# GpSimd makes the low halves of five weight chunks around the attention layer, by quarters between its powers; two roundings move ahead

## The diff under test

Of the eight chunks around the attention layer, GpSimd now makes `w_lo` for five (`G_L3G + 1`, `G_L3G + 3`, `G_L3F`, `G_L3F + 1`, `G_L3F + 3`), in quarters of 128 x 512, placed before and after its four powers. They count on a semaphore of their own, and whoever waits for a split chooses by the chunk. VectorE keeps the others. ScalarE rounds `G_L3F + 1` before the attention's turned values and `G_L3F + 3` before the turned middle rows. The loop of loads ends earlier and the rest is written out.

```diff
--- before.py
+++ after.py
@@ -57,6 +57,7 @@
 G_L3G = G_L2F + 64
 G_L3F = G_L3G + 4
 CHUNKS = G_L3F + 38
+POOLED = [G_L3G + 1, G_L3G + 3, G_L3F, G_L3F + 1, G_L3F + 3]
 
 
 class Pipe:
@@ -249,7 +250,11 @@
 
         def wait_split(engine, g, quarters=4, it=None):
 
-            engine.wait_ge(w_lo_ready, at(4 * g + quarters, 32, it))
+            if it is None and g in POOLED:
+                engine.wait_ge(sm("pool_split"), 4 * POOLED.index(g) + quarters)
+                return
+            others = g - sum(p < g for p in POOLED)
+            engine.wait_ge(w_lo_ready, at(4 * others + quarters, 32, it))
 
         def l0_bias_row(e):
 
@@ -323,10 +328,11 @@
 
             for g in range(2 * RAW_SLOTS):
                 load(g)
-            with sp.Fori(0, CHUNKS // RAW_SLOTS - 2) as it:
+            turns = (POOLED[0] - RAW_SLOTS) // RAW_SLOTS
+            with sp.Fori(0, turns) as it:
                 for g in range(2 * RAW_SLOTS, 3 * RAW_SLOTS):
                     load(g, it)
-            for g in range(CHUNKS // RAW_SLOTS * RAW_SLOTS, CHUNKS):
+            for g in range((2 + turns) * RAW_SLOTS, CHUNKS):
                 load(g)
             sp.wait_ge(sm("x_left"), 3)
             sp.dma_start(out[:, COL_HALVES[0]], X[:, COL_HALVES[0]]).then_inc(sm("out_written"), 16)
@@ -382,7 +388,23 @@
                 pool.partition_broadcast(bias_wide[:, s % WIDE_SLOTS], bias_row[:, part * D:(part + 1) * D],
                                          channels=P).then_inc(widened, 1)
 
+            def split_quarters(g, first, n):
+
+                for q in range(first, first + n):
+                    wait_rounded(pool, g, q // 2 * 2 + 2)
+                    pool.tensor_tensor(w_lo[:, g % SPLIT_SLOTS, q], raw[:, g % RAW_SLOTS, q],
+                                       w_hi[:, g % SPLIT_SLOTS, q].bitcast(F32), ALU.subtract).then_inc(sm("pool_split"), 1)
+
             for tag in NORMED[1:]:
+                if tag == "l3g":
+                    split_quarters(G_L3G + 1, 0, 4)
+                if tag == "l3g_mid":
+                    split_quarters(G_L3G + 3, 0, 4)
+                    split_quarters(G_L3F, 0, 4)
+                    split_quarters(G_L3F + 1, 0, 2)
+                if tag == "l3g_out":
+                    split_quarters(G_L3F + 1, 2, 2)
+                    split_quarters(G_L3F + 3, 0, 2)
                 inv_std(tag)
                 pipe = {"l0f": L0F, "l2f": L2F}.get(tag)
                 if pipe is not None:
@@ -395,6 +417,7 @@
                         widen(pipe, s)
                     pool.wait_ge(widened, pipe.widened + pipe.n - WIDE_SLOTS)
                     link(pool.memset(mhalf[:], -0.5))
+            split_quarters(G_L3F + 3, 2, 2)
 
         @block.scalar
         def _(act):
@@ -674,16 +697,16 @@
                 sm("l3g_v"), 1)
             exp_half(1)
             round_half(G_L3F, 2)
-            round_halves("l3g_aT", hT_hi[:, 0], "l3g_aThi")
             round_half(G_L3F + 1, 0)
             round_half(G_L3F + 1, 2)
+            round_halves("l3g_aT", hT_hi[:, 0], "l3g_aThi")
             round_half(G_L3F + 2, 0)
             round_half(G_L3F + 2, 2)
+            round_half(G_L3F + 3, 0)
+            round_half(G_L3F + 3, 2)
             round_halves("l3g_midT", XT, "l3g_midTs")
             act.wait_ge(sm("l3g_f1"), 1)
             act.activation(fT[0:32, :], ms[0:32, 0:P], ACT.Relu, bias=l3b1[:, 0:1]).then_inc(sm("l3g_f1s"), 1)
-            round_half(G_L3F + 3, 0)
-            round_half(G_L3F + 3, 2)
             round_x("l3f", True)
             pipeline(L3F, lambda: exp_logits("l3f", E8))
 
@@ -1517,9 +1540,7 @@
             dve.wait_ge(sm("rstd"), nth("rstd", "l3g"))
             dve.tensor_scalar(row[:, 7, 5:6], rstd[:, 1:2], DK ** -0.5, None, ALU.mult).then_inc(sm("q_scale"), 1)
             low_x("l3g")
-            split_chunk(G_L3G + 1)
             split_chunk(G_L3G + 2)
-            split_chunk(G_L3G + 3)
             for part in range(2):
                 dve.wait_ge(sm("l3g_kT"), part + 1)
                 dve.tensor_copy(scratch[:, 3 * D + part * 2 * P:3 * D + (part + 1) * 2 * P],
@@ -1549,9 +1570,7 @@
                 for js in [slice(0, 4)] if p == 0 else [slice(0, 2), slice(2, 4)]:
                     dve.tensor_tensor(weighed[:, js], sums[:, js, 0:DK], row[:, 3, hs][:, js].unsqueeze(2).broadcast_to(
                         [P, js.stop - js.start, DK]), ALU.mult).then_inc(sm("l3g_a"), 1)
-            split_part(G_L3F, 0, 1)
             low_halves("l3g_aThi", hT_hi[:, 0], hT_lo[:, 0], "l3g_aTlo")
-            split_part(G_L3F, 1, 1)
             for part, cols in enumerate(COL_HALVES):
                 if part == 0:
                     dve.wait_ge(sm("l3g_left"), 1)
@@ -1567,8 +1586,7 @@
             for cols in COL_HALVES:
                 times_rstd_plus(h[:, 1, cols], h[:, 1, cols], affine[:, 1, cols]).then_inc(sm("l3g_mid"), 1)
             link(dve.tensor_tensor(X[:], X[:], affine[:, 3], ALU.add))
-            split_part(G_L3F, 2, 2)
-            split_part(G_L3F + 1, 0, 1)
+            split_part(G_L3F + 2, 0, 2)
             dve.wait_ge(sm("l3g_mid"), 2)
             for part, cols in enumerate(COL_HALVES):
                 dve.wait_ge(sm("l3g_f2"), part + 1)
@@ -1581,11 +1599,8 @@
 
             statistics("l3f", X[:])
             centre_x()
-            split_part(G_L3F + 1, 1, 1)
             low_x("l3f")
-            split_part(G_L3F + 1, 2, 2)
-            split_part(G_L3F + 2, 0, 4)
-            split_part(G_L3F + 3, 0, 4)
+            split_part(G_L3F + 2, 2, 2)
 
             def route_l3():
                 dve.wait_ge(sm("rstd"), nth("rstd", "l3f"))
```

## The program it belongs to

```python
# layer 3, attention over the edges
q = (h @ Wq).reshape(n, H, DK); k = (h @ Wk).reshape(n, H, DK); v = (h @ Wv).reshape(n, H, DK)
e = einsum('ehd,ehd->eh', k[src], q[dst]) / sqrt(DK)
...                                   # softmax over the edges of each dst
a = segment_sum(attn[:, :, None] * v[src], dst, num_segments=n).reshape(n, DM)
x = _layernorm(h + a @ Wo, ln1_g, ln1_b)
f = relu(x @ W1 + b1) @ W2 + b2
return _layernorm(x + f, ln2_g, ln2_b)
# layer 3, experts
h = silu(einsum('td,ehd->teh', xf, w1)); eo = einsum('teh,edh->ted', h, w2)
routed = einsum('te,ted->td', comb, eo)
shared = silu(xf @ sg_gate.T) * (xf @ sg_up.T) @ sg_down.T
return routed + shared
```

## The kernel as it stood

| | |
|---|---|
| timed runs, us | 554.96, 555.47, 557.02 |
| median, us | 555.47 |
| span of the profiled execution, us | 553.4 |
| PE / DVE / ACT / POOL busy, share of the span | 97% / 90% / 77% / 18% |
| granted TensorE clock | full in all 40 slices |
| PE / DVE / POOL busy, 400 to 436 us (36 us) | 32.96 / 30.88 / 2.29 |
| PE / DVE / POOL busy, 449 to 553 us (104 us) | 101.47 / 92.83 / 0.00 |

### One profiled run, no edit

How to read it: one execution, slowest core, us unless ns; L and a number is a source line. 1 busy time by engine, 2 the same in 40 slices (tenths; PEclk the granted TensorE clock), 3 DMA queues, 4 the chain that set the end, 5 groups by cost and what they waited for, 6 DMA issues and landing times.

```text
span 553.4 us, 8558 instructions
## 1 busy us (share of the span) xinstructions
PE 539.3 (97%) x2812; PEld 447.5 (81%) x2812; DVE 499.2 (90%) x488; ACT 425.4 (77%) x442; POOL 98.8 (18%) x69
## 2 busy tenths in 40 slices
PE   7999999999899999999999999999999999999998
PEld 6787888888788887788888888888967778888887
DVE  5899999988788888999999999999898989989996
ACT  6687888874387879788888888888845297887883
POOL 2053340000000003344353354310000000000000
PEclk9999999999999999999999999999999999999999
DMA  7989999995269886889999999999990469999910
GB/s 296 410 311 425 419 400 359 359 343 210 82 245 347 313 310 229 330 327 343 360 355 348 364 355 339 364 364 338 339 369 40 163 256 389 340 371 349 338 73 20
DMA packets 27546, 170.08 MB, mean 307 GB/s; under 512 B 4777, under 2 KB 5162, under 8 KB 7547
## 3 DMA queue, kind: packets, MB, share of 16 engines
q1 hardware_dynamic: 25986, 166.72, 79.1%
q10 hardware_dynamic: 1536, 3.04, 2.0%
HBM read 169.49 MB, written 0.26 MB: 307 GB/s over the span
## 4 chain that ended last, share of the span: by engine, by line
PE 73%; issue 11%; DVE 9%; ACT 2%; POOL 0%; DVEq 0%; ACTq 0%; POOLq 0%
PE pre L711 30%; PE y L711 29%; PE tp L737 5%; DVE w_lo L1169 4%; PE pre L729 2%; PE y L729 2%; DVE w_lo L1176 1%; ACT w_hi L414 1%; PE tp L744 1%; PE wt L751 0%; PE wt L774 0%; PE pre L1056 0%; PE ms L764 0%; PE pre L933 0%; POOL rstd L358 0%
## 5 line engine op out<-in xcount | busy, mean ns | idle before, releaser
L1169 DVE TENSOR_TENSOR w_lo<-raw,w_hi 128x2048 fp32r<-128x2048 f32 x145 | 340.4, 2372 | 24.9 <-ACT w_hi L414 24.0
L414 ACT ACTIVATE w_hi<-raw 128x2048 fp32r<-128x2048 f32 x152 | 287.8, 1916 | 0.0
L487 ACT ACTIVATE hT_hi<-tp 128x512 fp32r<-128x512 f32 x66 | 39.5, 599 | 54.3 <-PE tp L737 54.2
L711 PE MATMUL pre<-w_hi,x_hi 128*128 128x512 f32 x292 | 79.3, 393 | 1.2 <-ACT x_hi L427 1.1
L711 PE MATMUL pre<-w_lo,x_hi 128*128 128x512 f32 x292 | 78.6, 391 | 0.3 <-DVE w_lo L1169 0.3
L711 PE MATMUL pre<-w_hi,x_lo 128*128 128x512 f32 x292 | 78.3, 390 | 0.0
L711 PE MATMUL y<-w_hi,hT_hi 128*128 128x512 f32 x252 | 73.9, 415 | 0.0
L711 PE MATMUL y<-w_lo,hT_hi 128*128 128x512 f32 x252 | 68.1, 392 | 0.0
L711 PE MATMUL y<-w_hi,hT_lo 128*128 128x512 f32 x252 | 67.7, 390 | 0.0
L711 PEld LDWEIGHTS pre<-w_hi,x_hi 128*128 128x128 f32 x292 | 54.0, 188 | 14.5 <-issue 3.0
L711 PEld LDWEIGHTS pre<-w_lo,x_hi 128*128 128x128 f32 x292 | 54.5, 188 | 12.5 <-DVE w_lo L1169 1.0
(11 more groups left out here) (340 smaller groups left out, 510.2 us busy)
## 6 DMA issues: line engine op xcount, KB each, us to landing
raw<-in_chunks SPq DMA_DIRECT2D x156, 1024.0 KB, 5.1
bias_wide<-in_L_ffn_b SPq DMA_DIRECT2D x4, 256.0 KB, 11.8
bias_wide<-in_L_ffn_b ACTq DMA_DIRECT2D x4, 256.0 KB, 6.2
side<-in_L_gnn_emb ACTq DMA_DIRECT2D x1, 512.0 KB, 6.4
affine<-in_L_ffn_W SPq DMA_DIRECT2D x1, 512.0 KB, 5.7
side<-in_L_ffn_W SPq DMA_DIRECT2D x1, 512.0 KB, 11.2
affine<-in_L_gnn_ln_g ACTq DMA_DIRECT2D x2, 256.0 KB, 5.8
affine<-in_L_gnn_ln_b ACTq DMA_DIRECT2D x2, 256.0 KB, 7.7
```

The source lines that it names most:

```text
L414: act.activation(w_hi[:, g % SPLIT_SLOTS], raw[:, g % RAW_SLOTS], ACT.Copy).then_inc(w_hi_ready, 4)
L487: act.activation(hT_hi[:, (s - 1) % 2], tp[:].rearrange("p (c n) -> p c n", n=P), ACT.Copy).then_inc(hT_hi_ready, 1)
L711: last = pe.matmul(dst, xs[:, k], ws[:, k], start=start and i == 0, stop=stop and i == len(passes) - 1, skip_group_check=seeded)
L1169: dve.tensor_tensor(w_lo[:, i], raw[:, g % RAW_SLOTS], w_hi[:, i].bitcast(F32), ALU.subtract).then_inc(w_lo_ready, 4)
```

## A guess before measuring

TensorE was taken to bound the stages around the attention layer, a chain of small steps the layer itself. From 555.5 us, less 0.7 gained, plus 2.2 for collisions with GpSimd, came 557.0 us, range 554.7 to 560.5.

## Timing with the edit

The kernel now needs 1.1% more time.

The kernel takes 563.33 us (median of 561.71, 563.26, 563.40 and 563.73) against 555.33 us (median of four runs, 554.96 to 557.02): the ratio is 1.0113, with an interval from 1.0085 to 1.0140, so it is 1.1% slower. The profiled execution is the one of 561.71 us; its span is 559.6 us, 6.2 us more than before.

What follows compares the result with a forecast made beforehand.

Steps and rivals of the forecast that it cites:

- The gain of at most 0.7 us: Around the attention layer: TensorE no longer waits 0.4 us for VectorE's copies and 0.3 us for a late expert-layer split.
- The two places: Attention layer's chain: centring at 402 us and two scalings at 426.39 us, exposed to GpSimd's quarters; about 2.2 us together.
- The price of a collision: Attention layer: up to 0.9 us per VectorE step meeting a quarter, estimated from a broadcast's 0.46 us; about 2.2 us together.
- The strongest other way: GpSimd around the attention layer: quarters costing a broadcast's 2.41 us overrun both later powers, giving about 561 us.

## Review

### Why the prediction was wrong

The prediction forecast 557.0 us (554.7 to 560.5), no change within half a per cent; measured were 563.33 us against 555.33, a ratio of 1.0113. The cause of the slowdown is that GpSimd's quarters hold VectorE's steps up at two places of the attention layer's chain, and that TensorE, idle meanwhile, drops its clock. With the quarters taken away from both places, and 16 of 20 still on GpSimd, the kernel takes as long as before (ratio 0.9993, interval 0.9976 to 1.0009); with only the second place cleared the ratio is 1.0034.

- **The gain of at most 0.7 us**, two waits of TensorE for VectorE, came out about as forecast. In the profiled execution with the change the attention scores come 0.5 us sooner after the products before them, and the program behind the layer is 0.4 us shorter. Little of the work taken from VectorE was on the path; with both places cleared VectorE is busy for 3.9 us less between 400 and 444 us and the time does not move.
- **The two places** where GpSimd's quarters would meet VectorE's chain were named rightly: the centring at 402 us and the scalings behind the second power.
- **The price of a collision, 0.46 to 0.9 us, one blocked step at each place and part of a second**, is the first of two steps that failed. It was scaled from a broadcast, which delays two VectorE splits by 0.46 us in all. An instruction that meets a quarter instead stands still for most of its 1.25 us, 0.9 to 1.1 us, and at both places both halves met one: the centring went from 0.61 to 2.44 us and the scalings from 0.88 to 2.81, so 3.8 us at two places instead of 2.2; the sum with X (0.69 to 1.75) and the split (1.23 to 2.11) followed. In the run with more warming transposes on TensorE, where it kept its clock, the next layer norm had to wait for that split: the product that it needs ended at 434.55 us, VectorE took it up at 435.61. With the scalings' operand moved to PSUM and GpSimd's program as it was, they took 0.87 us and the ratio fell to 1.0033. The Trainium skill, page "SBUF — State Buffer", section "Who interferes with whom", says that whoever issues first has the shared pair for the whole instruction and the other fully blocks; the traces agree, with 1.8 us more for two halves behind two quarters. By that rule and the measured quarter, the two places could cost up to 5 us (an estimate: four quarters of 1.25 us).
- **TensorE's clock** was no term of the sum, and this is the second step that failed. With the collisions at the 4.0 us that they cost on the path (measured with the clock held up), the sum would be 558.8 us, still in the range; the 2.6 us of the clock take it to 561.4 (estimates from these numbers). TensorE waited 1.42 and 0.84 us at the first place and 1.29 and 0.97 at the second, and behind both the granted clock was 0.72 of full speed, a mean between 1.2 and 2.4 GHz: a chunk's first four matmuls took 1.94 instead of 1.17 us, the 39 warming transposes 6.13 instead of 5.03. Nothing uses what these transposes make, they only bridge a wait; slowed down they outlast it, and the next turn begins 1.84 us after VectorE's centring instead of 0.40. With more transposes in the waits the clock stayed full while the collisions stayed as long, and the ratio fell from 1.0113 to 1.0044. From the products ahead of the attention layer to the first product behind it TensorE took 42.6 instead of 36.0 us: of these 6.6 us the waits are 4.0 and the clock 2.6.
- **The strongest other way, a quarter as long as a broadcast (2.41 us) that makes the powers late**, reached a time near the measured one, about 561 us, by a mechanism that did not occur: a quarter takes 1.25 us and GpSimd was idle for 3.0 and 3.3 us before the later powers.

What stays open: the median rose by 8.0 us and the profiled execution's span by 6.2; the change's other executions have spans of 561.2 to 562.0 us, and no trace of them was read. Executions also differ ahead of the attention layer. The profiled ones of the kernel before and of the change reached it at 400.4 us; in four of the five experiments they did so at 401.5 to 402.1 us, because of matmuls in the first 15 us that took longer there. Whether the untraced executions of the change did the same is not shown. With the first place alone cleared little was won (1.0093): in that profile the clock behind the second place fell further, to 0.66, for a reason that was not found, and TensorE waited 0.95 us for ScalarE behind a DMA issue of 2.52 us. So the first place's price, 0.4%, is shown only where the second is clear.

### What to carry to other kernels

Before work is put on GpSimd, look at which VectorE steps will run beside it, not only at how long GpSimd is free: a step with two operands in SBUF, or a `tensor_scalar` like the centring's on 128 x 256 values in SBUF, stood still here for most of a GpSimd instruction (0.9 to 1.1 of 1.25 us). Place such GpSimd work where VectorE reads PSUM or waits, or move one VectorE operand to PSUM, as for the scalings (0.87 us instead of 2.81). Count what TensorE does meanwhile as well: a bridge of warming transposes that was cut to the old wait no longer held the clock when the wait grew, and a fixed number of transposes at the lower clock (6.13 us instead of 5.03) became a delay of its own.

### What the runs showed of the hardware

A GpSimd subtraction of 128 x 512 float32 takes 1.25 us where nothing holds it up, against VectorE's 0.68. The wait is mutual: beside VectorE's splits at 404 to 413 us four quarters took 8.17 us instead of 5.0, while VectorE's 2048-column split took 2.64 us instead of 2.3, so the long VectorE instruction kept GpSimd out more than the reverse. A `tensor_scalar` with one SBUF tensor operand (the centring) was held up just as those with two were, while statistics over one SBUF operand kept their 0.43 us beside the same quarters; which property of the centring does it was not tried. The Trainium skill, page "SBUF — State Buffer", section "Who interferes with whom", names `tensor_scalar` among the operations that can enter a mode that takes the shared pair; the centring's 2.44 us agree. And the clock multiplied the loss: 4.0 us of waits in the attention layer became 6.6 us.
